# Attention scores as 64x64 array tiles, softmax by head, output weights' product behind the folded queries

**Profiler page.** One profiled execution on the slowest core, in us unless ns is written; L12 is line 12 of the kernel. 1 busy time (PEld: TensorE's weight loads), 2 busy tenths in 40 slices (PEclk: granted clock), 3 DMA queues, 4 the chain that ended last, 5 costly groups with the idle time before them and its releaser, 6 DMA issues.

```text
span 583.2 us, 9681 instructions
## 1 busy us (share of the span) xinstructions
PE 458.0 (79%) x3080; PEld 375.4 (64%) x3080; DVE 403.3 (69%) x1061; ACT 201.4 (35%) x469; POOL 182.0 (31%) x171
## 2 busy tenths in 40 slices
PE   5599999999999994358881599998995645988810
PEld 5467766776667994258771588886895635877800
DVE  6969888988897565636636648668855684666642
ACT  3224132213225531025430155563834402544500
POOL 4905101110010360355017011221168425541063
PEclk9799999999999995579996699999898556899965
DMA  8202220123012131134244024410056313454243
GB/s 279 85 1 73 72 73 3 69 72 122 14 62 97 46 128 36 41 96 131 89 153 136 22 74 136 129 33 29 1 163 195 94 26 91 128 131 106 75 117 108
DMA packets 27428, 51.53 MB, mean 88 GB/s; under 512 B 5184, under 2 KB 16832, under 8 KB 27392
## 3 DMA queue, kind: packets, MB, share of 16 engines
q1 hardware_dynamic: 23264, 39.79, 20.9%
q0 software_dynamic: 4128, 11.28, 7.7%
HBM read 40.83 MB, written 10.22 MB: 88 GB/s over the span
## 4 chain that ended last, share of the span: by engine, by line
PE 50%; issue 18%; DVE 17%; POOL 7%; DMA 4%; ACT 3%; another core or an unknown queue 1%; SPq 0%; POOLq 0%; ACTq 0%; DVEq 0%
PE ps L527 11%; PE ps L529 9%; PE ps L528 9%; PE ps L679 7%; POOL qc L507 4%; POOL probs L470 2%; PE ps L575 2%; PE ps L627 2%; PE ps L833 2%; DMA qc<-expert_rows,slot_i 1%; DVE newton L1196 1%; PE ps L548 1%; PE ps L585 1%; PE ps L797 1%; DVE hid L1473 1%
## 5 line engine op out<-in xcount | busy, mean ns | idle before, releaser
L470 POOL TENSOR_TENSOR probs<-probs,rowrec 128x512 f32<-128x512 f32 x28 | 28.6, 1043 | 164.2 <-DVE rowrec L1257 164.2
L491 POOL DMA_INDIRECT qb<-stream_rows,gather_rows x54 | 51.3, 949 | 76.9 <-DVE gather_rows L1426 35.9
L527 PE MATMUL ps<-big,ring_hi 128*128 x162 | 54.6, 337 | 18.7 <-DVE hid L1473 8.6
L929 ACT ACTIVATE big<-ps 128x512 fp32r<-128x512 f32 (+3 forms) x80 | 41.5, 560 | 60.6 <-PE ps L585 53.9
L1219 DVE TENSOR_TENSOR big<-ps,big 128x512 fp32r<-128x512 f32 (+3 forms) x80 | 47.3, 631 | 21.2 <-ACT big L929 21.0
L527 PE MATMUL ps<-xs_hi,A_hi 128*128 128x512 f32 x128 | 53.7, 420 | 6.0 <-DVE xs_lo L1210 6.0
L527 PE MATMUL ps<-big 128*128 128x256 f32 (+3 forms) x172 | 53.0, 308 | 0.0
L527 PEld LDWEIGHTS ps<-big,ring_hi 128*128 128x128 f32 x162 | 33.5, 207 | 30.0 <-issue 29.9
L528 PE MATMUL ps<-big 128*128 128x256 f32 (+3 forms) x172 | 52.4, 305 | 0.0
L529 PE MATMUL ps<-big 128*128 128x256 f32 (+3 forms) x172 | 52.3, 304 | 0.0
L528 PE MATMUL ps<-xs_lo,A_hi 128*128 128x512 f32 x128 | 51.5, 403 | 0.0
(11 more groups left out here) (156 smaller groups left out, 1136.7 us busy)
## 6 DMA issues: line engine op xcount, KB each, us to landing
WF<-ffn SPq DMA_DIRECT2D x18, 384.0 KB
expert_rows<-qs SPq DMA_DIRECT2D x54, 128.0 KB
W<-attn SPq DMA_DIRECT2D x8, 704.0 KB, 4.2
W<-attn SPq DMA_DIRECT2D x8, 672.0 KB, 4.0
W<-attn SPq DMA_DIRECT2D x16, 320.0 KB, 4.4
G<-ffn SPq DMA_DIRECT2D x7, 384.0 KB, 3.4
stream_rows<-qb SPq DMA_DIRECT2D x16, 128.0 KB, 2.4
X<-x SPq DMA_DIRECT2D x4, 256.0 KB, 4.9
```

What stands on the lines that cost most here:

```text
L470: nc.gpsimd.tensor_tensor(part, part, rowrec[:, 4 * h:4 * h + 4, :].unsqueeze(3).to_broadcast([P, 4, 2, L]), ALU.mult).then_inc(s.p, 1)
L491: nc.gpsimd.indirect_dma_start(XG[:, u, :], None, rows_d[n], bass.IndirectOffsetOnAxis(gather_rows[:, b:b + 1], 0)).then_inc(xg_landed[u], 16)
L527: nc.tensor.matmul(dst, lhs[0], rhs[0], start=start, stop=False)
L929: return nc.scalar.activation(dst, src, ACT.Copy)
```

**Starting point.**

| what | before |
|---|---|
| time, median of 3 (lowest to highest) | 581.77 us (579.69 to 584.33) |
| the profiled execution's own time | 585.02 us |
| its span | 583.2 us |
| granted TensorE clock, mean | 0.879 |
| TensorE (PE) busy | 458.0 us, 79% |
| VectorE (DVE) busy | 403.3 us, 69% |
| ScalarE (ACT) busy | 201.4 us, 35% |
| GpSimd (POOL) busy | 182.0 us, 31% |
| one pair in the loop of layer 0 | 19.25 us |
| one pair in the loop of layer 1 | 8.59 us |
| eight transposes (`L585`) in the chain of layer 0 | 0.87 us |
| `m`, eight instructions (`L772`) in layer 1 | 1.00 us |

**Reference program.**

```python
q_big = jnp.einsum('bshk,hkq->bshq', q_hk, w_kc_q)          # layer 0 then applies rope to q_big
q_r = jnp.einsum('bshq,hqr->bhsr', q_big, W_qr)
k_r = jnp.einsum('bld,hdr->bhlr', kv_r, W_kr)
scores = jnp.einsum('bhsr,bhlr->bhsl', q_r, k_r)
attn = jax.nn.softmax(scores, axis=-1)
ctx_c = jnp.einsum('bhsl,bld->bhsd', attn, kv_r)
ctx_lat = jnp.einsum('bhsd,hkd->bhsk', ctx_c, w_kc_kv)
ctx = ctx_lat.transpose(0, 2, 1, 3).reshape(Bv, Sv, H * K)
return ctx @ Wo.T
```

**Patch.** The zeros go: `keys` holds each batch's 64 keys once for each half of the partitions, without the block diagonal (and without GpSimd's clearing of it). A score product is now 64 rows by 64 columns of the array, one for each head and batch, with 64 keys as moving columns; a bank holds one head of all eight tiles. The softmax goes by head, after all scores of the pair, and the transposes wait for both heads. In layer 0 the output weights' product moves from ahead of the folded queries to behind them, with the waits for the transposes' lower parts and for the queries' evictions between its two halves, and the scores come after it; the eviction of its result and the load of the output weights move accordingly.

```diff
-        kbd = sb("kbd", [P, NB, 2 * L])
+        keys = sb("keys", [P, NB, L])
...
-                    load_pair(0, u, row(attn0, 2 * j + 2 + u))
+                    load_query_part(0, u, row(attn0, 2 * j + 2 + u))
+                    sp.wait_ge(at[0].n, 2 * j + u + 1)
+                    load_output_part(0, u, row(attn0, 2 * j + 2 + u))
...
-            nc.gpsimd.memset(kbd[:], 0.0).then_inc(zeros_ready, 1)
...
-                    for h in range(2):
-                        pool.wait_ge(s.rec, 2 * i + h + 1)
-                        part = probs[:, 4 * h:4 * h + 4]
+                    for a in range(2):
+                        pool.wait_ge(s.rec, 2 * i + a + 1)
+                        part = probs[:, :, a, :]
                         nc.gpsimd.tensor_tensor(
-                            part, part, rowrec[:, 4 * h:4 * h + 4, :].unsqueeze(3).to_broadcast([P, 4, 2, L]),
+                            part, part, rowrec[:, :, a].unsqueeze(2).to_broadcast([P, NT, L]),
                             ALU.mult).then_inc(s.p, 1)
...
-            def out_weights(s, w, bank, wo, wck):
+            def out_weights(s, w, bank, wo, wck, halfway=None):
 
                 for a in range(2):
+                    if a and halfway:
+                        halfway()
                     last = nc.tensor.matmul(psum[bank][a * DC:(a + 1) * DC, 0:DM],
...
             def scores(s, i):
+
                 for h in range(2):
-                    pe.wait_ge(s.g_ev, 2 * i + h + 1)
                     for t in range(4):
                         for b in range(2):
                             tok = (4 * h + t) * P + b * S
-                            last = nc.tensor.matmul(psum[6 + h][b * S:(b + 1) * S, t * P:(t + 1) * P],
-                                                    G[:, tok:tok + S], kbd[:, 2 * (4 * h + t) + b, :],
-                                                    start=True, stop=True)
+                            for a in range(2):
+                                rows = slice(a * DC, (a + 1) * DC)
+                                last = nc.tensor.matmul(psum[6 + a][b * S:(b + 1) * S, (4 * h + t) * L:(4 * h + t + 1) * L],
+                                                        G[rows, tok:tok + S], keys[rows, 2 * (4 * h + t) + b, :],
+                                                        start=True, stop=True)
                     last.then_inc(s.s, 1)
 
-            def transposes(s, i, banks):
-
+            def transposes(s, i, banks, halfway=None):
+
+                pe.wait_ge(s.p, 2 * i + 2)
                 for h in range(2):
-                    pe.wait_ge(s.p, 2 * i + h + 1)
+                    if h and halfway:
+                        halfway()
...
+                        query_latents(0, (0, 1))
                         pe.wait_ge(s.n_ev, i)
-                        query_latents(0)
+                        query_latents(0, (2,))
...
                     if not first:
                         score_weights(s, w, 3, WQR0, WKR0, P)
-                        pe.wait_ge(s.wo[u], 16 * count)
-                        out_weights(s, w, 2, WO0, WCK0)
...
                     if first:
-                        pe.wait_ge(kbd_ready, 1)
+                        pe.wait_ge(keys_ready, 1)
+                        pe.wait_ge(s.g_ev, 2)
                     else:
-                        pe.wait_ge(s.t_ev, 2 * i)
+
+                        def evicted():
+                            pe.wait_ge(s.t_ev, 2 * i)
+                            pe.wait_ge(s.g_ev, 2 * i + 2)
+
+                        pe.wait_ge(s.wo[u], 16 * count)
+                        out_weights(s, w, 2, WO0, WCK0, evicted)
                     scores(s, i)
...
-                        transposes(s, i - 1, (0, 1))
+                        transposes(s, i - 1, (0, 1), lambda: pe.wait_ge(s.g_ev, 2 * i + 2))
...
                         score_weights(s, i, 3, P, 3)
-                        out_weights(s, i, 2)
                     if first:
                         act.wait_ge(context_step, ROWS_READY)
                     queries(s, i)
+                    if not first:
+                        out_weights(s, i, 2)
...
-                copy(kbd[0:DC, :, 0:L], kvT_s[0:DC])
-                copy(kbd[DC:P, :, L:2 * L], kvT_s[DC:P]).then_inc(kbd_ready, 1)
+                copy(keys[:], kvT_s).then_inc(keys_ready, 1)
...
-                for h in range(2):
-                    dve.wait_ge(s.s, 2 * i + h + 1)
-                    sc = psum[6 + h][:].rearrange("p (t a l) -> p t a l", t=4, a=2)
-                    mx = rowmax[:, 4 * h:4 * h + 4, :]
+                dve.wait_ge(s.s, 2 * i + 2)
+                for a in range(2):
+                    sc = psum[6 + a][:].rearrange("p (t l) -> p t l", t=NT)
+                    mx = rowmax[:, :, a]
                     V.tensor_reduce(mx, sc, AX, ALU.max).then_inc(s.max, 1)
-                    dve.wait_ge(s.max, 2 * i + h + 1)
-                    V.tensor_tensor(probs[:, 4 * h:4 * h + 4], sc, mx.unsqueeze(3).to_broadcast([P, 4, 2, L]),
+                    dve.wait_ge(s.max, 2 * i + a + 1)
+                    V.tensor_tensor(probs[:, :, a, :], sc, mx.unsqueeze(2).to_broadcast([P, NT, L]),
                                     ALU.subtract).then_inc(s.sub, 1)
```

More of the change, by code:

```diff
@@ L165, in build @@
         COLS_READY, ROWS_READY = 3, 3 + 4 + 2 + 2
-        kbd_ready, vbd_hi, kv_ready = sem("kbd_ready"), sem("vbd_hi"), sem("kv_ready")
+        keys_ready, vbd_hi, kv_ready = sem("keys_ready"), sem("vbd_hi"), sem("kv_ready")
         out_written = sem("out_written")
@@ L384, in _ @@
                 sp.wait_ge(at[0].g, 2 * (HP - 1 + u))
+                sp.wait_ge(at[0].n, HP - 1 + u)
                 load_pair(1, u, attn1[u])
@@ L452, in vbd_lower @@
             def vbd_lower():
-                pool.wait_ge(zeros_ready, 4)
+                pool.wait_ge(zeros_ready, 2)
                 pool.wait_ge(vbd_hi, 1)
@@ L743, in body @@
                     if not first:
-                        transposes(s, i - 1, (0, 1))
+                        transposes(s, i - 1, (0, 1), lambda: pe.wait_ge(s.g_ev, 2 * i + 2))
                     if not final:
+                        if first:
+                            pe.wait_ge(s.g_ev, 2)
                         pe.wait_ge(s.t1_ev, i + 2)
@@ L949, in whole_tiles, with exps @@
                     copy(xnT[:, :, tk], psum[banks[b]][:].rearrange("p (c k) -> p c k", c=NCH)).then_inc(ln[n].whole.sem, 1)
-            def exps(s, i, h):
-                act.wait_ge(s.sub, 2 * i + h + 1)
-                part = probs[:, 4 * h:4 * h + 4]
+            def exps(s, i, a):
+                act.wait_ge(s.sub, 2 * i + a + 1)
+                part = probs[:, :, a, :]
                 nc.scalar.activation(part, part, ACT.Exp).then_inc(s.exp, 1)
@@ L1010, in body @@
                     queries(s, i)
+                    if not first:
+                        out_weights(s, i, 2)
                 def context_rows_upper():
+                    act.wait_ge(zeros_ready, 2)
                     for half, cols in ((slice(0, L), slice(0, DC)), (slice(L, P), slice(DC, 2 * DC))):
@@ L1024, in attention0 @@
                 transposed_tiles(0, 1, (6, 7))
-                act.wait_ge(zeros_ready, 3)
                 act.wait_ge(context_step, COLS_READY)
-                copy(kbd[0:DC, :, 0:L], kvT_s[0:DC])
-                copy(kbd[DC:P, :, L:2 * L], kvT_s[DC:P]).then_inc(kbd_ready, 1)
+                copy(keys[:], kvT_s).then_inc(keys_ready, 1)
                 body(0, first=True)
@@ L1239, in softmax_shift @@
             def softmax_shift(s, i):
-                for h in range(2):
-                    dve.wait_ge(s.s, 2 * i + h + 1)
-                    sc = psum[6 + h][:].rearrange("p (t a l) -> p t a l", t=4, a=2)
-                    mx = rowmax[:, 4 * h:4 * h + 4, :]
+                dve.wait_ge(s.s, 2 * i + 2)
+                for a in range(2):
+                    sc = psum[6 + a][:].rearrange("p (t l) -> p t l", t=NT)
+                    mx = rowmax[:, :, a]
                     V.tensor_reduce(mx, sc, AX, ALU.max).then_inc(s.max, 1)
-                    dve.wait_ge(s.max, 2 * i + h + 1)
-                    V.tensor_tensor(probs[:, 4 * h:4 * h + 4], sc, mx.unsqueeze(3).to_broadcast([P, 4, 2, L]),
+                    dve.wait_ge(s.max, 2 * i + a + 1)
+                    V.tensor_tensor(probs[:, :, a, :], sc, mx.unsqueeze(2).to_broadcast([P, NT, L]),
                                     ALU.subtract).then_inc(s.sub, 1)
             def softmax_sums(s, i, normalise=False):
[L1252 to L1257, removed]
+                for a in range(2):
+                    part, rec = probs[:, :, a, :], rowrec[:, :, a]
+                    dve.wait_ge(s.exp, 2 * i + a + 1)
+                    V.tensor_reduce(rowsum[:, :, a], part, AX, ALU.add).then_inc(s.sum, 1)
+                    dve.wait_ge(s.sum, 2 * i + a + 1)
+                    V.reciprocal(rec, rowsum[:, :, a]).then_inc(s.rec, 1)
                     if normalise:
```

(6 more changed lines are left out.)

**After the run.** The kernel now needs 3.4% more time.

The changed kernel takes 601.57 us (median of 10 runs, 597.24 to 603.28) beside 581.99 us for the kernel before (10 runs): a ratio of 1.0336, 95% interval 1.0308 to 1.0364. It is 19.6 us slower. The profiled execution took 603.54 us, with a span of 601.7 us.

The account below looks back on a forecast made before the run. It took the chain of softmax, folding, queries' evictions and scores to bound layer 0, and GpSimd's division, transposes and scores layer 1. Adding 3.5, 3.5 and 0.5 us for the last softmaxes gave +7.5 us: 589 us, range 578 to 600.

Parts of the forecast that it names:

- Direction: Whole kernel: TensorE's list shortens, the second chain lengthens; slower by over 1% 0.53, within 1% 0.32, faster by over 1% 0.15.
- the second chain: Both attention loops: scores, VectorE's softmax, GpSimd's division, transposes, scores again; runs almost as long as TensorE's work and gets longer.
- the chain's slack in layer 0: Layer 0's pair: the second half of the folding starts 0.9 us later than it could; that is all the slack.
- Layer 1's pair: Layer 1's attention loop: GpSimd's end to the softmax takes 3.4 us for 2.92; +0.5 us per pair, +3.5 us in all.
- Layer 0's pair: Layer 0's attention loop: 14.65 + 2.69 + 0.64 + 0.29 + 0.2 + 1.3 for scores: 19.75 us, about +3.5 us over seven pairs.
- The second half of the output product: Layer 0's pair: the scores wait for this half of the output weights' product, counted as 0.29 us.
- the link into the folding: Layer 0's pair: the folding's second half (2.69 us) needs the last rope operation, which ends 14.65 us after the softmax began.
- The ends of the attentions: Behind the pair loops of both layers: the two last softmaxes add 0.5 us together.
- The strongest way to the other side: Both layers: four tiles at a time, eviction hidden, TensorE the bound; 0.9 us less in each of 16 scores, near 568 us.

**Why it is slower, and where the prediction failed.**

**The main cause** is the order of waits that came with the layout by heads. Before, the scores, the softmax and the transposes ran in two halves of four tiles, and each half began as soon as its own part was there. In the changed kernel no part of the softmax begins before the last score, no score before the second eviction of the queries, no transpose before both heads are divided. Those three waits, put into the kernel before with nothing else of the change, take it from 582.61 to 612.73 us: 30.1 us. The late softmax alone costs 13.1 us and TensorE's two waits alone 17.0 us. The tiles by themselves are a gain: 64 instructions in 1.09 us on the chain for 1.79 before, and with the tiles and the waits, but without the moved product, the kernel took 600.29 us, 12.4 us less than the 612.73 us with the same waits and scores on the whole array. The moved product brings it to 601.57 us, a step that is not clear of the uncertainty. The gain of the tiles is smaller than the loss by the waits.

Not every wait was the layout's doing: the scores of the first four token tiles read only the first half of the folded queries, so by their operands they could begin after the first eviction. No run has tiles with that wait by halves, nor a softmax by halves of the tiles over both banks, so what either would give back is not shown.

A likely reason for the layout by heads: the Trainium skill, on the page "TensorEngine Tiling (Array Packing)", section "Gotcha 1: PSUM Pressure", says that different row tiles cannot use one PSUM bank at the same time and write to different ones. Here the two heads are the two row tiles; each has its own bank, and a bank is no longer half of the token tiles. No run here shows two row tiles on one bank.

**Direction, and the second chain.** The prediction said that TensorE's list gets shorter, that the chain of softmax, folding and scores gets longer, that the chain's slack in layer 0 is 0.9 us, and that the time therefore rises. The direction held: TensorE is busy for 4.1 us less and the kernel takes 19.6 us more. The size did not: it said 589 us, 578 to 600. Of its 7.5 us, 3.5 were for the pairs of layer 0, 3.5 for those of layer 1 and 0.5 for the last softmaxes; the traces show 7.7, 1.2 (with the experts ahead of layer 1) and 9.9. That layer 1 came out lower hid part of the other two misses, which was luck.

The slack did not hold either. The row below is the softmax of the kernel before from which the 0.9 us were counted:

```profile
82.25 0.69 DVE L1245 TENSOR_REDUCE rowmax<-ps 128x8 f32<-128x512 f32 x1 [2.01 <-PE ps L575]
```

The folding began 12.97 us behind it (at 95.22). In the changed kernel it began 12.40 us behind the softmax (97.23 less 84.83), as soon as the score weights were evicted. By these two numbers the chain had about 0.57 us to spare, an estimate.

**Layer 1's pair.** Said: 3.4 us from GpSimd's end to the softmax, +0.5 us per pair, +3.5 us in all. Measured: 3.24 us and 8.93 us per pair. The mechanism was right; the scores were taken as 1.3 us and took 1.16 (from 371.72), so the pair rose by 0.31 us (8.62 to 8.93), and layer 1's pairs with the experts ahead of them by 1.2 us.

**Layer 0's pair.** Said: 19.75 us, +3.5 us over seven pairs. Measured: 20.37 us, and 7.7 us to the end of the pairs. Three terms of the sum were off. The scores took 1.09 us, not 1.3. The second half of the output product was taken as half of 0.58 us; but its two halves had overlapped, and with a wait between them the second stands alone and delays the scores by 0.54 us (103.39 to 103.93). And the link into the folding was the wrong one: the prediction hung its second half on the last rope operation, 14.65 us after the softmax began, and put its end 2.69 us behind that, at 17.34. It ended at 17.79 (97.23 + 5.39 - 84.83), because the folding as a whole began late for that: the score weights wait for an earlier rope operation to free their bank, and their eviction, which the output product used to cover, now stands bare (TensorE idle for 0.66 us until ScalarE's eviction is done). With that product moved alone, in the kernel before, the same gap of 0.66 us appears, a pair takes 19.63 us and the kernel 585.82 us for 582.61. So the move, which looks as if it hid the queries' eviction, uncovers another one.

**The ends of the attentions: the step that failed.** The prediction gave the softmaxes of the two last pairs 0.5 us together. The stretches from the last scores of an attention to the next layer norm cost 9.9 us more in the traces (34.89 to 40.44 us in layer 0 and 50.49 to 54.87 in layer 1). It priced them as two more softmaxes and did not look at what TensorE does meanwhile: with no next pair behind, it runs out of work before both heads are divided, idles for 2.13 and 0.98 us in layer 0 and for 1.84 us ahead of the last transposes in layer 1, and runs at the lower clock behind that (0.50 for 6.6 us in layer 0, 0.53 for 9.5 us in layer 1). Before, four transposes came between and the longest of these gaps in layer 0 was 0.76 us, and the clock there stayed at 1.00; in layer 1 the kernel before had 3.8 us at 0.55. With the changed kernel's gaps filled by products that nothing reads, and no wait shortened, the clock stayed at 1.00 in the same stretches and the ends took 7.3 us less in the trace, 3.9 us less by the medians (597.63 for 601.57 us, with intervals that overlap a little, so the size of the gain is less sure than its cause). What stays, 2.4 us in layer 0 (37.24 for 34.89), is the waiting itself. The Trainium skill, on the page "TensorE: Matmul & The Clock Gate", Part 1, "What's actually happening", says that the array's clock has a half and a full rate, set by how busy TensorE has been; the traces agree, with 0.50 behind the gaps and 1.00 where they were filled.

**The strongest way to the other side** was that four tiles run at once, the eviction hides and TensorE remains the bound, near 568 us. Only its first part came near: 1.09 us for 0.9. TensorE's list was not the bound: its 4.1 us less of busy time bought nothing by themselves, and the faster scores helped only as a link of the chain of waits.

**What to carry to other kernels.**

Before splitting work along another axis, list which waits were by half and become whole: a faster step that must be complete before the next engine starts can be slower than a slow one that hands over in halves. A product that is to fill a gap must be judged by the gap it leaves as much as by the one it fills. And price the stretch behind a loop separately, where no next iteration covers a wait, and where TensorE may come back from idling at half its clock, as it did here.

**What was not expected of the hardware.**

- On 64x64 tiles, 64 instructions of 64 columns took 1.09 us: 4,096 columns, 3.8 per ns, where the 128x64 scores moved 4,096 columns in 1.79 us, 2.3 per ns. Each column now meets half as many rows, and twice the instructions still took 0.61 of the time. The gain is 1.64 times, counted from scores that already ran as two column halves of the array. The Trainium skill, page "TensorE: Matmul & The Clock Gate", section "Measured speedup vs the span model", gives 3.07 times for four row tiles of 32 rows at 512 columns; no run here has that form.
- Gaps of 2.13 and 0.98 us, with 1.09 us of transposes between them, were followed in layer 0 by 6.6 us at the lower clock (0.50). The kernel before, with a gap of 0.76 us in the same place, kept 1.00, and so did the changed kernel with its gaps filled.
- The two parts of the waits, 13.1 and 17.0 us, add up to the 30.1 us of both by the medians, but not in the single traces (10.9 and 12.7 for 28.8 us by the spans).
